# Linear attention of layer 1: 512-token diagonal blocks and running key-feature sums instead of all causal blocks

**Profiler page.** The page is one execution under the profiler, slowest core; times in us unless marked ns, Lnnn a source line. Parts: engine busy times, 40 slices in busy tenths (PEclk is TensorE's granted clock), DMA queues, the critical chain, the costliest instruction groups (busy, mean ns, idle before and its releaser), DMA issues. The chain is left out here.

```text
span 5591.1 us, 74207 instructions; the slowest of 8 cores (5459.5 to 5591.1 us)
## 1 busy us (share of the span) xinstructions
PE 4495.4 (80%) x22722; PEld 1786.0 (32%) x22722; DVE 2556.9 (46%) x4257; ACT 2457.9 (44%) x2824; POOL 430.2 (8%) x649
## 2 busy tenths in 40 slices
PE   0656565888888889549578997689979999999999
PEld 0322222333333333224231113311124444444444
DVE  1432333554545445346766554765523433333333
ACT  0343343776767677401355553555522232222222
POOL 1000001111111111100320000200000000000000
PEclk9877777998989999879775557855579999999999
DMA  6566665455565645357321002110022111011100
GB/s 136 140 168 175 169 164 172 153 172 166 153 182 148 186 152 169 110 151 226 91 69 25 16 13 80 50 43 17 10 86 90 36 36 45 30 36 36 46 29 27
DMA packets 348992, 559.76 MB, mean 100 GB/s; under 512 B 174952, under 2 KB 249704, under 8 KB 333864
## 3 DMA queue, kind: packets, MB, share of 16 engines
q1 hardware_dynamic: 321736, 426.03, 25.6%
q0 software_dynamic: 26880, 128.99, 8.6%
HBM read 378.84 MB, written 191.83 MB: 102 GB/s over the span
## 5 line engine op out<-in xcount | busy, mean ns | idle before, releaser
L851 ACT ACTIVATE b_ex<-b_sc 128x1024 bf16<-128x1024 f32 x1024 | 997.7, 1035 | 389.7 <-PE b_sc L740 151.6
L781 PE MATMUL b_oo<-b_ex,b_v 128*128 128x512 bf16 (+4 forms) x2528 | 686.4, 359 | 43.1 <-DVE b_ea L905 24.4
L1505 PE MATMUL f_oo<-f_a,e_v 128*128 128x512 bf16 (+3 forms) x1280 | 556.7, 536 | 72.6 <-DVE f_a L1603 37.7
L1705 PE MATMUL g_pgu<-g_wg,g_xq 128*128 128x512 fp8e4 x2048 | 486.4, 381 | 26.3 <-DMA g_wu<-h_wu 22.2
L1705 PE MATMUL g_pgu<-g_wu,g_xq 128*128 128x512 fp8e4 x2048 | 484.8, 380 | 0.0
L1806 DVE TENSOR_TENSOR g_gu<-g_pgu,g_sg 128x512 f32<-128x512 f32 x256 | 176.7, 691 | 648.3 <-PE g_pgu L1705 624.2
L1767 ACT ACTIVATE g_sg<-g_pgu,g_sga 128x512 f32<-128x512 f32 x256 | 175.8, 687 | 634.5 <-PE g_pgu L1705 634.5
L1733 PE MATMUL g_pd<-g_wd,g_hT 128*128 128x512 fp8e4 x2048 | 449.1, 380 | 1.0 <-DVE g_hT L1784 1.0
L740 PE MATMUL b_sc<-b_q,b_k 64*128 64x512 bf16 (+3 forms) x2432 | 426.1, 367 | 28.2 <-DVE b_t L868 23.5
L1545 ACT ACTIVATE f_a<-f_sc 128x1024 bf16<-128x1024 f32 (+1 forms) x320 | 287.3, 898 | 284.8 <-PE f_sc L1485 284.7
L1485 PE MATMUL f_sc<-e_uT 32*128 32x512 bf16 (+3 forms) x1280 | 334.0, 518 | 37.2 <-DVE f_dc L1597 20.8
(11 more groups left out here) (195 smaller groups left out, 5810.0 us busy)
## 6 DMA issues: line engine op xcount, KB each, us to landing
h_v<-a_v SPq DMA_DIRECT2D x64, 384.0 KB, 13.3
b_v<-h_v SPq DMA_DIRECT2D x32, 768.0 KB, 10.0
h_t<-b_rsb SPq DMA_DIRECT2D x32, 768.0 KB, 5.3
b_t<-h_t SPq DMA_DIRECT2D x32, 768.0 KB, 9.6
a_x<-x SPq DMA_DIRECT2D x32, 512.0 KB, 13.0
q_w<-wg POOLq DMA_DIRECT2D x16, 1024.0 KB, 11.4
h_k<-a_k SPq DMA_DIRECT2D x128, 128.0 KB, 2.5
q_w<-wu POOLq DMA_DIRECT2D x16, 1024.0 KB, 9.5
```

The source lines that it names most:

```text
L781: ins = pe.matmul(o_[:, a:b], tab[:, ci * 192 + 64 * h:ci * 192 + 64 * h + 128], ex[u % NA][:, h * 512 + a:h * 512 + b], start=(ci == 0), ...
L851: a.activation(ex[u % NA][:], sc[u % 2][:], AT.Exp, scale=0.125).then_inc(ex_ok, 1)
L1505: ins = pe.matmul(oo[:, r * 512 + j:(r + 1) * 512], v1[:, (ci * NPAIR + p) * 192 + 64 * (r % 2):(ci * NPAIR + p) * 192 + 64 * (r % 2) + 12 ...
L1705: ins = pe.matmul(pgu[bank][:], xqT[G % 2][:, k * 512 + r * 128:k * 512 + (r + 1) * 128], w_[:, k * INNER + c * 512:k * INNER + (c + 1) * ...
```

**Starting point.**

| | before |
|---|---|
| times measured (two) | 5573.62 and 5740.61 us, median 5657.11 |
| the profiled execution: time, and span of its slowest core | 5592.67 us, 5591.1 us |
| spans of the eight cores | 5459.5 to 5591.1 us |
| mean granted TensorE clock (slowest core) | 0.838 |
| first scores matmul of the attention, first sequence | at 2901.94 us |
| first transpose of the second sequence's projection | at 3447.13 us |
| 3745 to 4095 us (attention, second sequence): TensorE, ScalarE, VectorE busy | 318.83, 181.44, 203.94 of 350 us, clock 0.53 |
| 3500 to 3680 us (mostly projection): TensorE busy | 124.58 of 180 us, clock 0.78 |
| 4240 to 5591 us (feed-forward): TensorE busy | 1339.78 of 1351 us, clock 1.00 |

**Computes.**

```python
def _feature_map(x, gamma, beta):            # x: [.., 16]
    mu = x.mean(-1, keepdims=True)
    var = ((x - mu) ** 2).mean(-1, keepdims=True)
    xn = (x - mu) * jax.lax.rsqrt(var + EPS_LN) * gamma + beta
    x2 = (xn[..., :, None] * xn[..., None, :]).reshape(*xn.shape[:-1], d * d)
    return x2 * d ** (-0.5)                  # 256 features, symmetric in the two factors

q, k = (h @ Wq.T), (h @ Wk.T)                # 16 heads of 16
v = (h @ Wv.T)                               # 16 heads of 64
qf, kf = _feature_map(q, gamma, beta), _feature_map(k, gamma, beta)
# causal linear attention, o_i = sum over j <= i of (qf_i . kf_j) v_j
o = _chunk_linear_attn(qf, kf, v)
z = einsum('bthk,bthk->bth', qf, cumsum(kf, axis=1))
return (o / (z + EPS_Z)) @ Wo.T
```

**Change tried.** The 96 off-diagonal steps of each sequence go. For a query block past the first, the earlier keys enter through sums S of kf_j v_j over earlier 512-token blocks. The 256 symmetric features of a head are kept as 128 products (eight by sixteen) and eight more for the lower corner, with weights 1 or 2 in `ltab`. GpSimd makes the key features, VectorE the query features; TensorE flips the query features (16 transposes an item), sums the keys' (16 matmuls of 66 columns and four of 264), and multiplies queries by sums. The diagonal steps are of two heads instead of four, 128 in a sequence; the values and the normaliser's sums are now separate matmuls of 64 output columns, for two heads in the two column halves of the array. The output projection of tile n-6 is put inside item n, with the last ten tiles at the end. All squares are on ScalarE, the final products on GpSimd. `e_ub` keeps all tiles' features; for room, the q, k and v weights are stored to DRAM in the first sequence and loaded again in the second.

```diff
+VH = 66
...
-        wqk = pr.sbuf(ps, "e_wqk", [128, NK * 512], BF16)
-        wv = pr.sbuf(ps, "e_wv", [128, NK * D], BF16)
...
+        wo = pr.sbuf(ps, "e_wo", [128, NK * D], BF16)
         uT = pr.sbuf(ps, "e_uT", [128, 8 * T], BF16)
+        ub = pr.sbuf(ps, "e_ub", [128, NT * D], BF16)
+        v1 = pr.sbuf(ps, "e_v1", [128, NT * 16 * VH], BF16)
...
+                    if sq == 1 and tl == 1:
+                        s.dma_start(out=wqk[:], in_=d["h_wqk"].ap()).then_inc(w_back, 16)
+                        s.dma_start(out=wv[:], in_=d["h_wv"].ap()).then_inc(w_back, 16)
+                    if sq == 0 and tl == 8:
+                        s.wait_ge(w_ld, 32 * NK)
+                        s.dma_start(out=d["h_wqk"].ap(), in_=wqk[:]).then_inc(w_st, 16)
+                        s.dma_start(out=d["h_wv"].ap(), in_=wv[:]).then_inc(w_st, 16)
...
+OPLAG = 6
...
-    GRP = [(qt, g) for qt in range(4) for g in range(4)]
-    STEP = [(n, qt, g, ci) for n, (qt, g) in enumerate(GRP) for ci in range(4 * qt + 4)]
...
+                def keys(n):
+                    qt, g = ITEM[n]
+                    if n >= 2:
+                        g_.wait_ge(x_ok, x0 + x_at["st", n - 2] + 1)
+                    for tl in range(4):
+                        o = (4 * qt + tl) * D + 512 + 128 * g
+                        ins = g_.tensor_tensor(AP(kf[n % 2], tl * 512, [[2048, 128], [128, 4], [16, 8], [1, 16]]),
+                                               AP(ub, o, [[NT * D, 128], [32, 4], [0, 8], [1, 16]]),
+                                               AP(ub, o, [[NT * D, 128], [32, 4], [1, 8], [1, 16]]), ALU.mult)
+                    ins.then_inc(kf_ok, 1)
...
+                    for hb in range(2):
+                        c = slice(hb * 512, (hb + 1) * 512)
+                        p = 2 * g + hb
+                        ins = g_.tensor_tensor(o1[qt % 2][:, p * 512:(p + 1) * 512], ev[n % 2][:, c], rz[n % 2][:, c], ALU.mult)
+                    ins.then_inc(fin_ok, 1)
...
+                def scores(i):
+                    n, st = i // 8, i % 8
+                    qt, g = ITEM[n]
+                    hb, c = st // 4, st % 4
+                    j = c * 128
+                    ci = 4 * qt + c
+                    if i >= 2:
+                        pe.wait_ge(sq_ok, i0 + i - 1)
+                    for h in range(2):
+                        rows = slice(64 * hb + 32 * h, 64 * hb + 32 * h + 32)
+                        ins = pe.matmul(sc[i % 2][:, h * 512 + j:(h + 1) * 512],
                                         uT[rows, (4 + g) * T + ci * 128:(4 + g) * T + (ci + 1) * 128],
                                         uT[rows, g * T + qt * 512 + j:g * T + (qt + 1) * 512], start=True, stop=True,
+                                        tile_position=(64 * hb + 32 * h, 0))
...
+                    m = 2 * n + hb
+                    if c == 0:
+                        if m0 + m >= 1:
+                            pe.wait_ge(ov_ev, m0 + m)
...
+                        if qt >= 1:
+                            if hb == 0:
+                                pe.wait_ge(x_ev, x0 + x_at["tp", n] + 1)
+                                pe.wait_ge(st_ok, k0 + n - 3)
+                            else:
+                                pe.wait_ge(y_ev, y0 + y_at["tp", n] + 1)
+                            for base, out in ((0, ov), (64, oz)):
+                                for h in range(2):
+                                    r = 2 * hb + h
+                                    pe.matmul(out[64 * h:64 * h + 64, :],
+                                              sT[:, (4 * g + r) * 128 + base:(4 * g + r) * 128 + base + 64],
+                                              qT[n % 2][:, r * 512:(r + 1) * 512], start=True, stop=False,
...
+                            for base, out in ((0, ov), (64, oz)):
+                                for h in range(2):
+                                    r = 2 * hb + h
+                                    pe.matmul(out[64 * h:64 * h + 64, :],
+                                              sLT[32 * g:32 * g + 32, r * 128 + base:r * 128 + base + 64],
+                                              qlT[qt % 2][32 * g:32 * g + 32, :], start=False, stop=False,
+                                              skip_group_check=True, tile_position=(32 * g, 64 * h))
+                    pe.wait_ge(mk_ok, i0 + i + 1)
+                    first = qt == 0 and c == 0
+                    for h in range(2):
+                        r = 4 * g + 2 * hb + h
+                        pe.matmul(ov[64 * h:64 * h + 64, j:512], v1[:, (ci * 16 + r) * VH:(ci * 16 + r) * VH + 64],
+                                  A[i % 3][:, h * 512 + j:(h + 1) * 512], start=first, stop=False,
+                                  skip_group_check=True, tile_position=(0, 64 * h))
+                    for h in range(2):
+                        ins = pe.matmul(oz[64 * h:64 * h + 64, j:512], t["one64"][:],
+                                        A[i % 3][:, h * 512 + j:(h + 1) * 512], start=first, stop=False,
+                                        skip_group_check=True, tile_position=(0, 64 * h))
+                    ins.then_inc(av_ok, 1)
...
+                def flips(n):
+                    pe.wait_ge(qf_ok, k0 + n - 3)
+                    open_x(("tp", n))
+                    for r in range(2):
+                        for tl in range(4):
+                            ins = pe.transpose(Xb[:, r * 512 + tl * 128:r * 512 + (tl + 1) * 128],
+                                               qf[n % 2][:, tl * 512 + r * 128:tl * 512 + (r + 1) * 128], t["ident"][:])
+                    ins.then_inc(x_ok, 1)
...
+                def states(n):
+                    qt, g = ITEM[n]
+                    pe.wait_ge(kf_ok, k0 + n + 1)
+                    open_x(("st", n))
+                    for tl in range(4):
+                        for r in range(4):
+                            vo = ((4 * qt + tl) * 16 + 4 * g + r) * VH
+                            ins = pe.matmul(X[:, r * VH:(r + 1) * VH], kf[n % 2][:, tl * 512 + r * 128:tl * 512 + (r + 1) * 128],
+                                            v1[:, vo:vo + VH], start=(tl == 0 and r == 0), stop=False, skip_group_check=True)
...
+                for n, (qt, g) in enumerate(ITEM):
+                    for st in range(8):
+                        i = 8 * n + st
+                        if i + 2 < 128:
+                            scores(i + 2)
+                        values(i)
+                        if st == 1 and n >= OPLAG:
+                            outproj(n - OPLAG, 0)
+                        if st == 3 and 4 <= n + 1 < 16:
+                            flips(n + 1)
+                        if st == 5 and n >= OPLAG:
+                            outproj(n - OPLAG, 1)
+                        if st == 5 and g == 2 and qt < 3:
+                            flip_low(qt + 1)
+                        if st == 7 and qt < 3:
+                            states(n)
+                for tile in range(16 - OPLAG, 16):
+                    outproj(tile, 0)
+                    outproj(tile, 1)
...
+                def square(i):
+                    c = i % 4
+                    j = c * 128
+                    a.wait_ge(sc_ok, i0 + i + 1)
                     if i >= 3:
+                        a.wait_ge(av_ok, i0 + i - 2)
+                    a.activation(A[i % 3][:].rearrange("p (r c) -> p r c", c=512)[:, :, j:512],
+                                 sc[i % 2][:].rearrange("p (r c) -> p r c", c=512)[:, :, j:512], AT.Square,
+                                 scale=0.5).then_inc(sq_ok, 1)
...
+                def sums(m):
+                    n, hb = m // 2, m % 2
+                    a.wait_ge(av_ok, i0 + 4 * m + 4)
+                    if hb == 0 and n >= 2:
+                        a.wait_ge(z_wr, 32 * (b0 + n - 1))
+                    a.copy(zs[n % 2][:, hb * 512:(hb + 1) * 512], oz[:]).then_inc(oz_ev, 1)
...
+                def evac(m):
+                    n, hb = m // 2, m % 2
+                    v.wait_ge(av_ok, i0 + 4 * m + 4)
+                    if hb == 0 and n >= 2:
+                        v.wait_ge(fin_ok, b0 + n - 1)
+                    v.tensor_copy(ev[n % 2][:, hb * 512:(hb + 1) * 512], ov[:]).then_inc(ov_ev, 1)
...
+                    ins = v.tensor_tensor(AP(qf[n % 2], tl * 512, [[2048, 128], [128, 4], [16, 8], [1, 16]]),
+                                          AP(ub, o, [[NT * D, 128], [32, 4], [0, 8], [1, 16]]),
+                                          AP(ub, o, [[NT * D, 128], [32, 4], [1, 8], [1, 16]]), ALU.mult)
...
+                    v.wait_ge(x_ok, x0 + x_at["st", n] + 1)
+                    if qt == 0:
+                        v.tensor_copy(S[:, g * w:(g + 1) * w], X[:, 0:w]).then_inc(x_ev, 1)
+                    else:
+                        v.tensor_tensor(S[:, g * w:(g + 1) * w], X[:, 0:w], S[:, g * w:(g + 1) * w], ALU.add).then_inc(x_ev, 1)
...
+                    v.drain()
```

(191 more changed lines are left out.)

221 lines of the change are left out of this document (107 added, 114 removed).

**Effect.** The kernel now needs 8.6% less time.

The changed kernel takes 5106.35 us (median of 11) against 5589.46 us (median of 10): 0.9138 of the time before, interval 0.909 to 0.9185. The profiled execution took 5106.35 us against 5592.67 us. In some executions the cores of one die run slower whatever the kernel: the ratio leaves these out, as is one of experiment 3 (5115.91 us), and of experiment 6, where all three executions were so (5634.29 to 5765.79 us), only the four cores of the other die are used.

The account below looks back on a forecast made before the run. TensorE was taken to bound layer 1's attention. 289 - 115 - 10 - 20 = 144 us a sequence, with 40 us for the clock 184; 2 x 184 - 12 = 356 us off 5592 gave 5230 us, range 5100 to 5350.

Parts of the forecast that it names:

- the step on the clock: Layer 1's attention: TensorE's clock, 0.59 before, would be nearer 0.65 in part, worth another 40 us a sequence.
- the one on the output projection: Six projection tiles of a sequence, moved among the items, would run at a lower clock and cost 20 us more.
- TensorE bounds, everything is on the path: Layer 1's attention: TensorE, busy 465.91 of 530 us, bounds it, and everything there is on the path setting the end.
- 289 us a sequence removed (96 steps of 3.01 us): Layer 1's attention: leaving out 96 full steps in each sequence removes about 289 us at 3.01 us a step.
- The diagonal costs about what it did: Diagonal steps: eight steps of two heads would cost about as much as four steps of four heads.
- The 8 us for an item: Diagonal steps of an item: an average step of 320 columns takes about 1 us at the low clock, 8 us together.
- Column halves side by side: Value matmuls of the new steps: column halves run side by side; one after the other would cost 90 us a sequence.
- Additions of 9.6 us for each item: The sums' work: products 3.6 us, transposes 2, key sums 2, waiting for VectorE perhaps 2; 115 us in a sequence.
- 10 us a sequence more of stops at the single banks: Single banks for values and sums, emptied 32 times, would stop TensorE for perhaps 10 us more than before.
- The forecast net gain of a sequence: Layer 1's attention: 144 us net at the low clock, with another 40 us for the higher clock, 184 us a sequence.
- The 60 us given for the projection of both sequences: Output projection: it would stay about 60 us for both sequences, ten tiles of each still at the end.
- 12 us to load weights again: Loading 3 MB of weights again would cost some 12 us, once.

Follow-up runs that it names:

- experiment 3: The changed kernel without the sums' whole path (features, transposes, sums, products with them), diagonal steps and moved output projection kept: 4982.41 us beside 5512.66 us of before.
- experiment 6: The changed kernel with two-head steps for every causal block, no key-feature sums, output projection after all items: stretch 1165 us, median of the first four cores.

**Why the prediction was right in its direction, and what it mis-sized.**

The measured outcome is 494 us off the stretch from the first score matmul to the feed-forward, and 483 us off the kernel. About half of it is removed work, and most of the other half is a higher clock of TensorE. In three parts, each measured as a kernel, with two-head steps called new: new steps for all causal blocks with the output projection last took 117 us off; moving the projection among these steps, 123 us; key-feature sums in place of the off-diagonal blocks, 254 us. The first two remove no work from TensorE (a pair of new steps took 3.08 us at the low clock, the old step of four heads 3.01 us); they came with a clock that rose from 0.62 to about 0.70, then 0.84. Fewer waits are the smaller share of these two: TensorE's idle time in the second sequence's attention was 64 us before and 51 us with both in place. The split of the first two is uncertain by some 45 us, as the cores of the kernel between them differed (1104.7 to 1191.5 us), and each part compares kernels on different chips, which leaves some 30 us open.

The shares also depend on the order. Taken from the old kernel, with nothing in their place, the off-diagonal blocks were worth 557 us, and all that was added cost 63 us. From the changed kernel, putting the projection back last costs only 41 us; that fewer steps are left to slow down (256 against 640) is the likely reason.

The forecast was 5230 us, with a range of 5100 to 5350 us. The measured 5106.35 us lie 6 us above its lower end, so the range held by luck: the step on the clock failed, and the one on the output projection had the wrong sign.

- **TensorE bounds, everything is on the path:** right. The attention of a sequence fell by 253 and 248 us on the slowest cores and the kernel's profiled time by 486 us.
- **289 us a sequence removed (96 steps of 3.01 us):** right at the old clock. The old kernel with diagonal blocks alone was 557 us shorter in the stretch, against 2 x 289 = 578 us.
- **The diagonal costs about what it did:** right as a difference. The stretch took 725.3 us with only the old diagonal steps, and 694.8 us with only the new ones and the projection moved, 15 us a sequence less, at a clock of 0.76 against 0.67. The 8 us for an item (one query block with four heads) left out its waits: on all cores the first item of the kernel with only the new steps took 10.7 us.
- **Column halves side by side:** right. Two matmuls of 512 columns took 0.24 us at the higher clock and 0.43 us at the lower, about as one full-width matmul does (0.21 and 0.43 us). The Trainium skill, "TensorEngine Tiling (Array Packing)", Key Properties, says that different tiles can execute in parallel; the trace agrees.
- **Additions of 9.6 us for each item:** oversized. With the sums' path left out the stretch was 93 us shorter, so it costs 3.9 us an item net. The forecast priced it at the lower clock: products with the sums 3.6 us (2.2 us measured at the higher one), transposes 2 us (1.0), key sums 2 us (1.1). The other 2 us, a wait for VectorE's update of the sums, doesn't show among TensorE's waits: the sums are first used three items later.
- **10 us a sequence more of stops at the single banks:** about 6 us. In the first sequence TensorE waited 5.6 us for copies out of the output banks before and 11.7 us after; all its idle time there fell from 63 to 49 us.
- **Clock about 0.65 in the attention, worth 40 us a sequence:** the step that failed. It was 0.82 and 0.80. The forecast net gain of a sequence was 184 us and the measured one 251 us (half of 531.2 + 531.9 - 277.8 - 283.6). TensorE was busy 229 us; at 0.65 the same work would take about 229 x 0.82 / 0.65 = 289 us, 60 us more, which is nearly the whole gap. This is an estimate from those rows. It holds the added work too, so it overlaps with the additions' term above and is not to be summed with it.
- **Output projection among the steps costs 20 us for its lower clock:** wrong in sign. It ran at a high clock there and raised that of the steps around it: with the projection last, the third and fourth blocks fell to 0.58, and the stretch took 41 us more. The 60 us given for the projection of both sequences are those of one, as the row counts 256 matmuls, 16 for each of 16 tiles; the sum doesn't change by it, since the projection stays.
- **12 us to load weights again:** TensorE's idle time ahead of the second sequence grew from 14.03 to 22.31 us, 8 us. The third tile's load queued behind the 3 MB, and VectorE takes that tile's statistics before it finishes the first tile's.

That line, VectorE's statistics of the third tile, in the changed kernel:

```profile
3208.30 0.69 DVE L1362 BATCH_NORM_STATS2 e_st<-e_x 128x6 f32<-128x512 f32 x1 [6.78 <-DMA e_x<-h_x]
```

Why was the old clock low at all, with TensorE busy almost without a gap? Its scores ran in row strips of 32, in turns with full matmuls. With those strips replaced by matmuls over all 128 rows, and nothing else changed (the scores then sum four heads, so it is no longer the same attention), the clock of the attention went from 0.59 to 0.90 and a full step from 3.01 to 1.91 us. The kernel was 99 us faster (5413.86 against 5512.66 us, one execution each), though the array had more to do. That the strips kept the clock low is shown; whether it was their few rows or the changes between two shapes of matmul is not. In the old trace TensorE was busy 160.44 of 173 us and its clock was 0.54:

```profile
3920.00:4093.00 173.00, 160.44 (x477) 27.77 (x476) 96.31 (x168) 90.93 (x123) 0.00 (x0) 0.54 0.04 10
```

The Trainium skill, "TensorE: Matmul & The Clock Gate", What's actually happening, says that activity releases the throttle. The engine in that row was active nearly throughout and stayed near the lower level, so the measurement decides here. Why the new steps, which still hold strips, run partly at the higher level is seen but not explained: their clock was 0.58 in the later blocks of the changed kernel with the projection last, and 0.67 to 0.75 in the stretch with all causal blocks and the projection last.

**What to carry to other kernels.**

Before pricing new TensorE work, ask which clock it will get; a stretch at the lower one can give as much by another mix of matmuls as by fewer of them (240 and 254 us here). If strips of few rows alternate with full matmuls at 1.2 GHz though TensorE has no gaps, try the wasteful full-row form, or put dense work that must be done anyway among the steps, and read the granted clock of the stretch. Algebra that turns a causal triangle into diagonal blocks plus running sums pays too, but price it against the old work at the clock that this work could have had. Here the off-diagonal blocks were worth 557 us in the old steps, but 347 us (1042.2 to 694.8) in the new ones; the sums gave 93 us of that back, so 254 us were left.

**What was not expected of the hardware.**

- More work was faster: eight full matmuls of 512 columns a step at the higher clock (1.91 us) beat four full and four in strips at the lower (3.01 us).
- Going between strips and full tiles comes with about 0.11 us more at either clock: a pair of strips of 512 columns cost 0.54 us at the lower (0.43 without) and 0.32 us at the higher (0.21 without), so strips side by side saved only 0.11 us against two full matmuls at the higher clock (0.43 us).
- VectorE's masks of 128x256 took 422 ns on average instead of 290 ns, and one product of query features 1.27 us instead of 0.43 us, in the stretches where GpSimd now works. On core 1 of the changed kernel, 72 of the 256 masks ran at the same time as a GpSimd instruction and took 819 ns on average; the other 184 took 279 ns, none over 294 ns. Of the query products the 30 beside GpSimd took 1.24 us and the other 66 took 0.43 us. So the delay goes with GpSimd's work; no run took this work alone away.
